# Span registers loaded before the second sort, first gathers unpaced, one tile left out, later outputs, and one comparison per group in the first sums

## The edit

The registers that hold the blocks' first tiles are loaded ahead of `seg0_vector` instead of inside `a_vector`. The gathers of groups 2 and 3 no longer wait for queries in mid-group. Tile 439, which never holds an edge, is not gathered in any of the three passes, and the waits count what was issued. Of the four shifts of the logits, and of their exponentials, the last three move into the loop of the first sums, four and two groups ahead of their use, and `vw0` moves to memory that the scans do not use. In that loop one comparison over four tiles takes the place of four. Outputs in the last stage are added four steps after their chunk began instead of three.

```diff
+TILES = (E + NB * (P - 1)) // P
+SHIFTED = 4
...
-        take = taker(work, 2 * TG * P + 4 * BC * P // 2 + 2 * TG * DM)
-        vw0 = take(2, TG, VW0)
+        vw0 = work[:, 0:2 * TG * VW0].rearrange("p (n j c) -> p n j c", n=2, j=TG)
...
+        def landed(group, slots):
+
+            had = sum(min(TILES - (m % NG) * TG, TG) for m in range(group % slots, group + 1, slots))
+            return 16 * had
...
                 for j in range(TG):
                     t = g * TG + j
-                    if j == TG // 2:
-                        since(gp, s_qe0, g - SLOTS + 3)
+                    if t == TILES:
+                        break
+                    if j == TG // 2 and g >= SLOTS:
+                        gp.wait_ge(s_qe0, g - SLOTS + 3)
...
             one_hot_t(0)
-            dve.wait_ge(s_span, 1)
-            load_spans()
             for g in range(NG):
                 if g + 1 < NG:
                     one_hot_t(g + 1)
-                dve.wait_ge(s_kv0[g % SLOTS], 16 * TG * (g // SLOTS + 1))
+                dve.wait_ge(s_kv0[g % SLOTS], landed(g, SLOTS))
...
-            for lo, hi in PIECES:
-                nc.vector.tensor_tensor(LGT[:, :, lo:hi], LGT[:, :, lo:hi], bwd[:, 0:H0, lo + 1:hi + 1],
-                                        ALU.subtract).then_inc(s_shift, 1)
-            dve.wait_ge(s_shift, len(PIECES))
+            shift_vector(dve, 0)
+
+        def shift_vector(dve, n):
+            lo, hi = PIECES[n]
+            nc.vector.tensor_tensor(LGT[:, :, lo:hi], LGT[:, :, lo:hi], bwd[:, 0:H0, lo + 1:hi + 1],
+                                    ALU.subtract).then_inc(s_shift, 1)
...
-            for n, (lo, hi) in enumerate(PIECES):
-                act.wait_ge(s_shift, n + 1)
-                at = S0[:, lo:hi, 2:W0P]
-                nc.scalar.activation(at, at, ACT.Exp).then_inc(s_ex, 1)
+            exponentials(act, 0)
+
+        def exponentials(act, n):
+            lo, hi = PIECES[n]
+            act.wait_ge(s_shift, n + 1)
+            at = S0[:, lo:hi, 2:W0P]
+            nc.scalar.activation(at, at, ACT.Exp).then_inc(s_ex, 1)
 
         def b_vector(dve):
             vstep(nc.vector.memset(vw0[:, :, :, D0 + H0:VW0], 0.0))
             for g in range(NG):
+                for n in range(1, len(PIECES)):
+                    if g == PIECES[n][0] // TG - SHIFTED:
+                        shift_vector(dve, n)
                 since(dve, s_sum0, g - SLOTS + 1)
-                for j in range(TG):
-                    t = g * TG + j
-                    done = nc.vector.tensor_scalar(R[:, g % SLOTS, j, :], iota[:, :], seg0[:, t:t + 1], None,
-                                                   ALU.is_equal)
-                done.then_inc(s_R0, 1)
+                own = seg0[:, g * TG:(g + 1) * TG].unsqueeze(2).to_broadcast([P, TG, P])
+                nc.vector.tensor_tensor(R[:, g % SLOTS, :, :], iota[:, :].unsqueeze(1).to_broadcast([P, TG, P]), own,
+                                        ALU.is_equal).then_inc(s_R0, 1)
...
         def b_scalar(act):
             for g in range(NG):
+                for n in range(1, len(PIECES)):
+                    if g == PIECES[n][0] // TG - SHIFTED // 2:
+                        exponentials(act, n)
...
                     t = g * TG + j
+                    if t == TILES:
+                        break
                     gp.indirect_dma_start(
                         out=ring[s][:, j, :], out_offset=None, in_=kv1_d[l],
...
-                dve.wait_ge(s_kv1[s], 16 * TG * (n // RING + 1))
+                dve.wait_ge(s_kv1[s], landed(n, RING))
...
-            for t in range(C + 3):
-                for lag, fn in enumerate((weighted, residual, norm, output)):
+            for t in range(C + 4):
+                for lag, fn in ((0, weighted), (1, residual), (2, norm), (4, output)):
                     if 0 <= t - lag < C and (last or fn is not output):
                         fn(t - lag, *FIRST[t - lag])
...
             group_vector(dve)
+            dve.wait_ge(s_span, 1)
+            load_spans()
             seg0_vector(dve)
             a_vector(dve)
```

More of the change, by code:

```diff
@@ L59 @@
 assert T * P + P > E + NB * (P - 1) and T % BC == 0 and BC % TG == 0
+assert T - TILES < TG and 2 * VW0 < 2 * P and PIECES[1][0] // TG > SHIFTED
 assert EC % 4 == 0 and PC % EG == 0 and T * (LOW - 1) < 1 << 24 and NPAD * P < LOW * LOW and T <= 512
@@ L1049, in a_scalar @@
             for g in range(NG):
-                act.wait_ge(s_kv0[g % SLOTS], 16 * TG * (g // SLOTS + 1))
+                act.wait_ge(s_kv0[g % SLOTS], landed(g, SLOTS))
                 nc.scalar.copy(values[:, g * TG:(g + 1) * TG, :], kv_near[:, g % SLOTS, :, D0:2 * D0]).then_inc(s_vc, 1)
```

## What the kernel has to compute

```python
edge_index = jnp.stack([src, dst])
h = jnp.maximum(_layernorm(x, axis=-1), 0.0)
# first attention: q, k, v are (E, 8, 8)
logits = jnp.sum(q[dst_e] * k[src_e], axis=-1) * scale + attn_bias
attn = _segment_softmax(logits, dst_e, E)          # with the maximum of each segment
out = segment_sum(v[src_e] * attn[..., None], dst_e, E)
x = x + out.reshape(E, EMBED) @ Wo + bo
h = jnp.maximum(_layernorm(x, axis=-1), 0.0)
embeds = h @ W_P_w + W_P_b + W_pos
for l in range(2):                                 # rows = src, cols = dst
    att = exp(clip(sum(q[rows] * k[cols]), -10, 10))     # (e, 4)
    res = att / (segment_sum(att, rows)[rows] + 1e-8) * v[cols]
    embeds = _layer_norm(segment_sum(res, rows) + embeds, ln_scale[l], ln_bias[l])
x = x + embeds @ inv_w + inv_b
```

## Where the time went without the edit

| | |
|---|---|
| time, median of three runs | 2701.12 us (2696.52 to 2707.3) |
| the profiled execution: time, span | 2699.1 us, 2697.3 us |
| busy: TensorE, VectorE, ScalarE, GpSimd | 1945.2, 1721.5, 1107.3, 1736.1 us |
| first gather pass, GpSimd's first to last gather issue | 624.14 to 1195.02 us |
| first sums, TensorE's first to last product | about 1270 to 1395 us |
| last stage, after the second layer's sums | 2654.50 us to the end |

### Profiler output for the unedited kernel

The page is one execution under the profiler, slowest core; times in us unless marked ns, Lnnn a source line. Parts: engine busy times, 40 slices in busy tenths (PEclk is TensorE's granted clock), DMA queues, the critical chain, the costliest instruction groups (busy, mean ns, idle before and its releaser), DMA issues.

```text
span 2697.3 us, 37130 instructions
## 1 busy us (share of the span) xinstructions
PE 1945.2 (72%) x10325; PEld 1579.0 (59%) x10325; DVE 1721.5 (64%) x6026; ACT 1107.3 (41%) x2943; POOL 1736.1 (64%) x1772
## 2 busy tenths in 40 slices
PE   6888888842476667752987878777776777777775
PEld 2555555532344444431875777777774777777775
DVE  8777777763589986668984454444546454444544
ACT  6444444420155555541114444444444444444441
POOL 3677777776777777750002777777772777777772
PEclk8555555555588777775997777777777777777775
DMA  2000000013222222330003444444452444444432
GB/s 88 4 5 5 5 5 5 5 29 98 76 79 77 77 78 76 81 43 0 2 2 107 130 127 131 128 131 129 127 122 81 131 126 131 127 130 131 126 118 33
DMA packets 114108, 209.39 MB, mean 78 GB/s; under 512 B 46138, under 2 KB 57212, under 8 KB 113532
## 3 DMA queue, kind: packets, MB, share of 16 engines
q0 software_dynamic: 69632, 146.42, 19.9%
q1 hardware_dynamic: 44284, 60.61, 7.3%
HBM read 193.30 MB, written 13.60 MB: 77 GB/s over the span
## 4 chain that ended last, share of the span: by engine, by line
POOL 46%; PE 19%; issue 17%; DVE 15%; DMA 3%; ACT 1%; DVEq 0%; POOLq 0%; SPq 0%
POOL arena L1350 19%; POOL kv L1350 12%; POOL kv L956 12%; PE PS L1217 5%; PE PS L631 5%; PE PS L608 2%; DVE arena L456 2%; POOL sorted_d L691 2%; DVE arena L541 2%; DVE arena L535 2%; DMA kv<-kv_d,S 1%; PE PS L628 1%; DVE arena L451 1%; PE PS L581 1%; PE PS L1453 1%
## 5 line engine op out<-in xcount | busy, mean ns | idle before, releaser
L1350 POOL DMA_INDIRECT arena<-kv_d,S x528 | 514.7, 975 | 160.9 <-issue 160.6
L1350 POOL DMA_INDIRECT kv<-kv_d,S x352 | 343.1, 975 | 326.9 <-DMA kv_d<-arena 220.2
L1453 PE MATMUL PS<-work,R 128*128 128x128 f32 x1760 | 507.2, 384 | 34.1 <-DVE work L1385 33.8
L1444 PE MATMUL PS<-arena,work 128*128 x1760 | 358.1, 367 | 236.8 <-DVE work L1369 224.5
L691 POOL DMA_INDIRECT sorted_d<-S,rows x416 | 416.0, 1000 | 170.6 <-issue 146.0
L956 POOL DMA_INDIRECT kv<-kv_d,S x440 | 429.2, 975 | 146.6 <-issue 127.1
L1444 PEld LDWEIGHTS PS<-arena,work 128*128 128x128 f32 x1760 | 308.0, 263 | 251.2 <-issue 251.0
L1453 PEld LDWEIGHTS PS<-work,R 128*128 128x128 f32 x1760 | 360.8, 254 | 53.6 <-issue 53.2
L1455 PEld LDWEIGHTS PS<-wts,R 128*128 128x128 f32 x1760 | 355.3, 250 | 0.0
L787 PE MATMUL PS<-kv,work 128*128 128x440 f16 x832 | 230.3, 437 | 140.8 <-DVE work L765 139.4
L1426 ACT ACTIVATE wts<-red 128x16 f32<-128x16 f32 x220 | 47.5, 216 | 639.7 <-DVE red L1377 639.7
(11 more groups left out here) (280 smaller groups left out, 3060.1 us busy)
## 6 DMA issues: line engine op xcount, KB each, us to landing
work<-segT_d SPq DMA_DIRECT2D x165, 256.0 KB, 3.3
kv<-kv_d,S POOLq DMA_INDIRECT x792, 2.6
arena<-kv_d,S POOLq DMA_INDIRECT x528, 2.8
sorted_d<-S,rows POOLq DMA_INDIRECT x416, 2.1
kv_d<-arena SPq DMA_DIRECT2D x12, 512.0 KB, 2.9
sorted_d<-S SPq DMA_DIRECT2D x1, 2200.0 KB, 7.8
S<-sorted_d SPq DMA_DIRECT2D x1, 2040.0 KB, 8.6
work<-in_edge_attr_dram SPq DMA_DIRECT2D x1, 1660.0 KB
```

The costliest lines, as they stand in the source:

```text
L1350: gp.indirect_dma_start(out=ring[s][:, j, :], out_offset=None, in_=kv1_d[l], in_offset=bass.IndirectOffsetOnAxis(ap=S1[:, t, 1:2], axis=0) ...
L1444: done = nc.tensor.matmul(banks[7][:, j * DM:(j + 1) * DM], RT[:, g % 2, j * P:(j + 1) * P], table[:, ds(blocks[g % 3][j] * (3 * DM), DM)] ...
L1453: nc.tensor.matmul(PS[:, ds(blocks[g % 3][j] * DM, DM)], R[:, s, j, :], vw[:, n % 3, j, :], start=False, stop=True, skip_group_check=True)
```

## Forecast, written ahead of the run

GpSimd's gathers were taken to pace the first pass's start, VectorE the first sums (TensorE after the change), and VectorE's projection waits to lengthen last-stage steps. 9 + 1.5 + 1 + 13 + 12 = 36 us; 2701 - 36 = 2665 us, between 2652 and 2679.

## On the chip

New time over old: 0.9862, so faster.

The changed kernel takes 2665.3 us (median of four runs, 2657.91 to 2669.53) against 2701.29 us before (2696.52 to 2707.3): the ratio is 0.9862, 95% interval 0.9846 to 0.9877, or 36.0 us less. The executions that were profiled span 2697.3 and 2665.0 us, 32.3 us apart.

| stretch of the profiled execution, us | before | after | difference |
|---|---|---|---|
| start to first gather of the first pass | 624.14 | 623.78 | -0.4 |
| first gather to VectorE's clearing of PSUM (end of the pass) | 580.15 | 569.91 | -10.2 |
| clearing to first shift | 57.33 | 57.32 | 0.0 |
| first shift to the reciprocal behind the first sums | 133.88 | 122.98 | -10.9 |
| that reciprocal to the mean of the second normalization | 16.05 | 18.51 | +2.5 |

What follows compares the result with a forecast made beforehand.

Steps and rivals of the forecast that it cites:

- 9 + 1.5 us forecast: First gather pass: registers loaded earlier and unpaced gathers start group 4 about 9 us sooner; the left-out tile saves about 1.5 us.
- the mechanism of the comparison: First sums: one 512-column comparison replaces four, a group falls from 1.11 to TensorE's 1.03 us, 110 x 0.08 = 9 us.
- the step on the shifts: Front of the first sums: most of 6.64 us of shifts leave, 5 us, into VectorE's slack, less 1 to 2 us for exponentials.
- 12 us forecast: Last stage: outputs one step later avoid 2.81 us waits, VectorE's 3.45 us set the pace, at most one wait returns: 12 us.
- 1 us forecast for the tile that both leave out: Both layers: TensorE's queued sums hide nearly all of the saved gather, leaving about 1 us together.
- The strongest way to the other side: First sums: broadcast comparison at 1.2 us, group 1.53 us, sums grow by 46 us, kernel near 2718 us; chance of slower 0.03.

## Afterwards

### Why the time came out as predicted, and which step did not

The kernel went from 2701.3 to 2665.3 us, as forecast. That this meets the 2665 us to a fraction of a microsecond is luck: single runs lie between 2657.9 and 2669.5 us, the forecast's terms add up to 36.5 us and not to its 36, and two of them were wrong in opposite directions. **The main cause is that VectorE's in-order program no longer holds back other engines at three places:** a register load at the start of the first gather pass (10.2 us with the pacing and the dropped tile), four comparisons per group in the first sums (13 us), and a wait for a projection in each step of the last stage (12.7 us). Undoing one part at a time shows each, but for the dropped tile, whose share is read from the traces alone.

**First pass: right in mechanism and size (9 + 1.5 us forecast, 10.2 us measured).** GpSimd's gathers, 1.25 us apart, set the pace of this pass, so a stop at its start is never made up. Before, they stopped for 4.49 and 4.88 us while VectorE spent 9.10 us on loading span registers. Loaded ahead of the pass, the registers delay nothing: its first gather starts at 623.8 us instead of 624.1. After, group 4's first gather comes 8.7 us earlier, and the last gather and its landing are 1.7 us shorter (a gather of 1.25 us, and 7.4 instead of 7.9 us to VectorE's use). The two edits, registers early and gathers unpaced, act together: with the registers loaded late again and the gathers free the pass is 7.9 us longer; with the registers early and the gathers paced it is 4.7 us longer (one run each; the pass itself varies by up to 1.8 us).

**First sums: the mechanism of the comparison was right, its term too small; the step on the shifts failed; the two errors nearly cancelled.** The first sums work in groups of four tiles: VectorE compares node numbers to write one-hot matrices and weights the values, and TensorE multiplies the two. The forecast said that VectorE sets the pace at 1.11 us a group, that one comparison of 512 columns costs about what a weighting of that width does, and that TensorE then sets the pace. All three hold: the comparison takes 0.69 us, and with four comparisons put back the loop takes 131.1 us instead of 120.5. But TensorE's group is 0.98 us, not the 1.03 us assumed, so the comparison was sized at 9 us where it is worth 13: with all shifts ahead of the loop, as before, and only the comparison new, first shift to reciprocal takes 120.8 us against 133.9.

Three of the four shifts, subtractions of up to 1.99 us each on VectorE, moved from the front into this loop. The forecast gave that another 3 to 4 us, since they would "fit into VectorE's new slack". This step failed: they gain nothing, 2665.3 us with three shifts in the loop and 2664.3 us with all ahead of it. TensorE's 0.98 us is so close to what VectorE needs (0.94 us, from the start of one comparison to the start of the next where it does not wait) that there is 0.04 us of slack per group, and TensorE is at most two groups behind. A shift of 1.99 us therefore leaves it without work for 1.4 to 1.6 us. Three such pauses are 4.5 us, and in the execution profiled after the change the clock was granted at 0.62 for the 4.5 us that followed two of them, by estimate 1.4 us more each: 7.3 us lost in all, against 5.6 us won ahead of the loop (first shift to first product 2.5 instead of 8.1 us). In three other executions with the same instructions there the stretch took 120.3 to 122.1 us, against 120.8 with all shifts ahead, so it also varies which of the two is ahead. The forecast counted on 0.08 to 0.10 us of slack per group; summed over the loop that looked like room, but a shift needs its 2 us at once.

**Last stage: right in mechanism and size (12 us forecast, 12.7 measured).** Each output stood in VectorE's program ahead of the next chunk's work and waited 2.81 us for TensorE's projection of the chunk just normalized. One step later the projection is done, a step falls from 6.2 to 3.3 us, and the stage from 42.5 to 29.9 us. At its end three shorter waits remain (1.08, 2.03 and 1.28 us), where the forecast allowed one; the step came out below the forecast's 3.45 us. With the old lag put back alone the stage takes 42.5 us again, and the kernel 2679.8 us.

**Layers: 1 us forecast for the tile that both leave out, not shown.** From layer 1's reciprocal to layer 2's the profiled executions of kernels with the same instructions there differ by 2.7 us (616.9 to 619.5), more than the tile could bring.

**Not in the forecast:** between the first sums and the second normalization 2.5 us came back in the profile after the change, along with a lower granted clock of TensorE behind the same 4.3 us pause: the next 25 products ran in a stretch of 6.0 us at 0.52, before in one of 5.0 us at 0.69. Of the five kernels that each undo one part of the change, two (all shifts ahead of the loop; registers loaded late) have 16.0 us there like the kernel before, and three have 18.9 to 19.0 us. The change edits nothing there, and no run shows it to be the reason. It may be part of why the profiles differ by 32.3 us and the medians by 36.0; that is not shown.

The strongest way to the other side, a broadcast comparison at twice the price, did not come: it took 0.69 us alone, as the layers' weighting of the same width does.

### What to carry to other kernels

Look for waits inside an in-order program that stand ahead of work which does not need them: a register load, or the use of another engine's result in the step that produces it, can be moved a step without making anything faster, and here two such moves were worth 21 us (8.5 us in the first pass, with the gathers unpaced as well, and 12.7 us in the last stage). Where one engine has only just ceased to set the pace, a long instruction does not fit into its slack merely because the sum of the slack is large enough: compare it with how far the other engine is behind, here at most two groups of 1 us. When two edits are forecast in one sum, undo them singly, since a right total can hold two wrong terms.

### What the runs showed of the hardware

**A comparison with a scalar per partition waited for a memset of GpSimd, one with a broadcast tensor did not.** With four comparisons put back, the first four ran beside a memset of GpSimd and took 3.12 us; later ones took 0.86. The first of them alone took 2.67 us, where later ones take 0.27, and ended at 1255.22, 0.08 us behind the memset (timeline of that kernel, the first comparison alone and then the four together):

```profile
1252.38 2.76 POOL L1264 MEMSET kv<- 2x3200 f32 x1 [66.22 <-DVE S L1158]
1252.55 2.67 DVE L1207 TENSOR_SCALAR R<-iota,seg 128x128 f32<-128x128 f32 x1
1252.55 3.12 DVE L1207 TENSOR_SCALAR R<-iota,seg 128x128 f32<-128x128 f32 x4
...
1255.93 0.86 DVE L1207 TENSOR_SCALAR R<-iota,seg 128x128 f32<-128x128 f32 x4
```

In the changed kernel the single comparison started beside the same memset and took no longer than elsewhere, as in three more kernels (0.69 us each time):

```profile
1252.13 2.76 POOL L1262 MEMSET kv<- 2x3200 f32 x1 [66.33 <-DVE S L1158]
1252.31 0.69 DVE L1206 TENSOR_TENSOR R<-iota,seg 128x512 f32<-128x512 f32 x1
```

The Trainium skill, page "SBUF — State Buffer", section "Who interferes with whom", says that VectorE's tensor_scalar can take a mode that uses the port pair it shares with GpSimd, in which the later of the two is blocked until the other ends, while a tensor_tensor with two inputs in SBUF contends only with GpSimd instructions that read SBUF. These rows agree: a memset only writes, the tensor_tensor took 0.69 us beside it, and the first tensor_scalar, which started behind the memset, ended only after it (1255.22 and 1255.14). Which mode it ran in no row shows, and the wait was seen in one execution. With only one shift ahead of the sums, the change's form of comparison thus also avoids 2.4 us at their start; in the kernel before, the memset was over (1265.50) before the first comparison (1268.62).

**TensorE's clock after a short pause.** Behind twelve pauses of 1.4 to 1.6 us (three shifts in each of four profiled executions, with the same first sums) the mean granted clock of the next 4.5 us or so was 0.62 or 0.63 six times and 1.00 six times. Behind three longer pauses of 1.8 to 1.9 us, with four comparisons put back, it was 1.00 each time. So the length of the pause does not tell whether the clock falls.
